# Mix stage: output product and second moments from three passes of split high and low parts

## What was changed

Each operand is split: high = the value written as fp32r, low = value minus high, written as fp32r. A product is high*high + high*low + low*high in fp32r. `wp` is split once, by ACT (high) and DVE (low); `att` per tile by ACT, which already copied it, and DVE; `xn` per tile by ACT (high) and POOL (low). The moments of a tile run three tiles later instead of two, `x2` gets four buffers instead of three, and some buffers move.

```diff
@@ -844,7 +844,7 @@
 
     with ExitStack() as ctx:
         sb, psum, sem = allocators(nc, ctx, "mx")
-        XB, NB = 4, 3
+        XB, NB, XN, BACK = 4, 4, 3, 3
         w_nat, w_turned, keys, cov, mean_x, _, _, _ = staging(ring_all)
 
 
@@ -852,10 +852,15 @@
         wp = spare[:, 0:DC * D].rearrange("p (c e) -> p c e", c=DC)
         xt = [spare[:, (DC + u) * D:(DC + 1 + u) * D] for u in range(XB)]
         at = [spare[:, (8 + u) * D:(9 + u) * D] for u in range(2)]
-        att = [spare[:, (10 + u) * D:(11 + u) * D] for u in range(2)]
+        att = [sb(f"att{u}", [P, D])[:] for u in range(2)]
         x2 = [spare[:, (12 + u) * D:(13 + u) * D] for u in range(NB)]
-        sums = spare[:, 15 * D:16 * D]
-        xn = [sb(f"xn{u}", [P, D]) for u in range(NB)]
+        sums = sb("sums", [P, D])[:]
+        wp_hi = sb("wp_hi", [P, DC, D])
+        wp_lo = sb("wp_lo", [P, DC, D])
+        att_lo = [sb(f"att_lo{u}", [P, D]) for u in range(2)]
+        x_hi = [sb(f"x_hi{u}", [P, D]) for u in range(NB)]
+        x_lo = [sb(f"x_lo{u}", [P, D]) for u in range(NB)]
+        xn = [spare[:, 10 * D:11 * D], spare[:, 11 * D:12 * D], sb("xn", [P, D])[:]]
         ident = sb("ident", [P, P])
         ones = sb("ones", [P, P])
         st = sb("st", [P, 6])
@@ -872,7 +877,12 @@
         x_in = [sem(f"x_in{u}") for u in range(XB)]
         at_made = sem("at_made")
         at_turned = sem("at_turned")
+        wp_hi_made = sem("wp_hi_made")
+        wp_lo_made = sem("wp_lo_made")
         att_made = sem("att_made")
+        att_lo_made = sem("att_lo_made")
+        x_hi_made = sem("x_hi_made")
+        x_lo_made = sem("x_lo_made")
         y_full = sem("y_full")
         x2_made = sem("x2_made")
         stats_done = sem("stats_done")
@@ -938,15 +948,23 @@
                 pool.wait_ge(xn_made, t + 1)
                 wait_count(pool, sums_done, t)
                 if t == 0:
-                    pool.tensor_copy(sums, xn[0][:]).then_inc(sums_done, 1)
+                    pool.tensor_copy(sums, xn[0]).then_inc(sums_done, 1)
                 else:
-                    pool.tensor_tensor(sums, sums, xn[t % NB][:], ALU.add).then_inc(sums_done, 1)
+                    pool.tensor_tensor(sums, sums, xn[t % XN], ALU.add).then_inc(sums_done, 1)
 
             pool.memset(ones[:], 1.0 / (B * TQ)).then_inc(const_done, 1)
+            def low_tokens(t):
+
+                pool.wait_ge(x_hi_made, t + 1)
+                wait_count(pool, cov_done, t - NB + 1)
+                pool.tensor_tensor(x_lo[t % NB][:].bitcast(F32R), xn[t % XN], x_hi[t % NB][:],
+                                   ALU.subtract).then_inc(x_lo_made, 1)
+
             for t in range(NT + 2):
                 if t < NT:
                     gather_heads(t)
                 if t >= 2:
+                    low_tokens(t - 2)
                     add_sums(t - 2)
 
         @block.tensor
@@ -954,7 +972,7 @@
             def turn_attended(t):
                 pe.wait_ge(at_made, t + 1)
 
-                wait_count(pe, att_made, t - 1)
+                wait_count(pe, att_lo_made, t - 1)
                 for d in range(DC):
                     last = pe.transpose(tp[t % 2][:, d * P:(d + 1) * P], at[t % 2][:, d * P:(d + 1) * P], ident[:])
                 last.then_inc(at_turned, 1)
@@ -963,26 +981,39 @@
                 pe.wait_ge(att_made, t + 1)
 
                 wait_count(pe, x2_made, t - 1)
+                if t == 0:
+                    pe.wait_ge(wp_hi_made, 1)
                 for d in range(DC):
-                    last = pe.matmul(yp[t % 2][:], att[t % 2][:, d * P:(d + 1) * P], wp[:, d, :],
-                                     start=(d == 0), stop=(d == DC - 1))
+                    pe.matmul(yp[t % 2][:], att[t % 2][:, d * P:(d + 1) * P].bitcast(F32R), wp_hi[:, d, :].bitcast(F32R),
+                              start=(d == 0), stop=False)
+                if t == 0:
+                    pe.wait_ge(wp_lo_made, 1)
+                for d in range(DC):
+                    pe.matmul(yp[t % 2][:], att[t % 2][:, d * P:(d + 1) * P].bitcast(F32R), wp_lo[:, d, :].bitcast(F32R),
+                              start=False, stop=False)
+                pe.wait_ge(att_lo_made, t + 1)
+                for d in range(DC):
+                    last = pe.matmul(yp[t % 2][:], att_lo[t % 2][:, d * P:(d + 1) * P].bitcast(F32R),
+                                     wp_hi[:, d, :].bitcast(F32R), start=False, stop=(d == DC - 1))
                 last.then_inc(y_full, 1)
 
             def products(t):
-                pe.wait_ge(xn_made, t + 1)
+                pe.wait_ge(x_lo_made, t + 1)
+                hi, lo = x_hi[t % NB], x_lo[t % NB]
                 for a in range(DC):
-                    last = pe.matmul(cp[a][:, a * P:D], xn[t % NB][:, a * P:(a + 1) * P], xn[t % NB][:, a * P:D],
-                                     start=(t == 0), stop=(t == NT - 1))
+                    for one, other in ((hi, hi), (hi, lo), (lo, hi)):
+                        last = pe.matmul(cp[a][:, a * P:D], one[:, a * P:(a + 1) * P].bitcast(F32R),
+                                         other[:, a * P:D].bitcast(F32R),
+                                         start=(t == 0 and other is hi and one is hi),
+                                         stop=(t == NT - 1 and one is lo))
                 last.then_inc(cov_done, 1)
 
             pe.wait_ge(ident_here, 16)
-            for t in range(NT + 2):
+            for t in range(NT + BACK):
                 if t < NT:
                     turn_attended(t)
-                if t >= 2:
-                    products(t - 2)
-                if t == 0:
-                    pe.wait_ge(wp_in, 16)
+                if t >= BACK:
+                    products(t - BACK)
                 if t < NT:
                     output(t)
             pe.wait_ge(const_done, 2)
@@ -995,18 +1026,29 @@
                 act.wait_ge(at_turned, t + 1)
 
                 wait_count(act, y_full, t - 1)
-                act.activation(att[t % 2], tp[t % 2][:], ACT.Copy).then_inc(att_made, 1)
+                act.activation(att[t % 2].bitcast(F32R), tp[t % 2][:], ACT.Copy).then_inc(att_made, 1)
 
             def spread(t):
                 act.wait_ge(stats_done, t + 1)
                 act.activation(sd[:], mv[:, 1:2], ACT.Sqrt, bias=eps[:]).then_inc(sd_done, 1)
 
+            def high_tokens(t):
+                act.wait_ge(xn_made, t + 1)
+
+                wait_count(act, cov_done, t - NB + 1)
+                wait_count(act, x_lo_made, t - NB + 1)
+                act.activation(x_hi[t % NB][:].bitcast(F32R), xn[t % XN], ACT.Copy).then_inc(x_hi_made, 1)
+
             act.wait_ge(const_done, 2)
+            act.wait_ge(wp_in, 16)
+            act.activation(wp_hi[:].rearrange("p c e -> p (c e)").bitcast(F32R), wp.rearrange("p c e -> p (c e)"),
+                           ACT.Copy).then_inc(wp_hi_made, 1)
             for t in range(NT + 1):
                 if t < NT:
                     copy_attended(t)
                 if t >= 1:
                     spread(t - 1)
+                    high_tokens(t - 1)
             act.wait_ge(cov_done, NT)
             act.activation(cov[:, 0, P:D], cp[0][:, P:D], ACT.Copy, scale=2.0)
             for a in (0, 3):
@@ -1015,6 +1057,13 @@
         @block.vector
         def _(vec):
             chain = Chain(vec, dve)
+
+            def low_attended(t):
+                vec.wait_ge(att_made, t + 1)
+
+                wait_count(vec, y_full, t - 1)
+                vec.tensor_tensor(att_lo[t % 2][:].bitcast(F32R), tp[t % 2][:], att[t % 2],
+                                  ALU.subtract).then_inc(att_lo_made, 1)
 
             def normalize(t):
                 vec.wait_ge(x_in[t % XB], 16 * (t // XB) + 16)
@@ -1032,13 +1081,19 @@
                                          op0=ALU.mult, op1=ALU.mult).then_inc(scale_done, 1)
                 vec.wait_ge(scale_done, t + 1)
 
-                wait_count(vec, cov_done, t - NB + 1)
-                wait_count(vec, sums_done, t - NB + 1)
-                vec.tensor_scalar(xn[t % NB][:], x2[t % NB], norm[:, t, 0:1], norm[:, t, 1:2], ALU.mult,
+                wait_count(vec, x_lo_made, t - XN + 1)
+                wait_count(vec, sums_done, t - XN + 1)
+                vec.tensor_scalar(xn[t % XN], x2[t % NB], norm[:, t, 0:1], norm[:, t, 1:2], ALU.mult,
                                   ALU.add).then_inc(xn_made, 1)
 
             vec.memset(eps[:], EPS).then_inc(const_done, 1)
+            vec.wait_ge(wp_hi_made, 1)
+            vec.tensor_tensor(wp_lo[:].rearrange("p c e -> p (c e)").bitcast(F32R), wp.rearrange("p c e -> p (c e)"),
+                              wp_hi[:].rearrange("p c e -> p (c e)"), ALU.subtract).then_inc(wp_lo_made, 1)
+            low_attended(0)
             for t in range(NT):
+                if t + 1 < NT:
+                    low_attended(t + 1)
                 normalize(t)
             vec.wait_ge(cov_done, NT)
             for a in (1, 2):
```

## What the kernel has to compute

```python
x  = x + xattn(layernorm(x), ctx)       # ends in  out @ w_proj   (512 x 512)
xn = layernorm(x)                       # 2048 tokens, 512 wide, no gain or bias
q  = xn @ w_q                           # 512 x 2048
mean = q.mean(tokens); var = q.var(tokens)   # feeds the batch norm of the router
```

## Where the time went without the edit

| what | value |
|---|---|
| time, median of 3 | 2748.74 us |
| profiled execution: its own time, its span | 2749.5 us, 2747.7 us |
| PE, DVE, ACT, POOL busy, whole span | 92%, 68%, 35%, 61% |
| mix stage, first heads scaled to last moments copied | 1200.3 to 1309.6 us |
| in 1230 to 1300 us: PE busy, granted TensorE clock | 69.0 of 70 us, 1.00 |
| same stretch: DVE, ACT, POOL busy | 29.2, 10.1, 24.7 us |
| ACT copy of 512 columns (L998), mean | 597 ns |
| ACT pass over 1024 columns (L722), mean | 1021 ns |
| DVE add of 512 columns (L1024), mean | 691 ns |
| POOL 512 columns: sums (L943), heads (L933), mean | 1264, 1073 ns |
| last tile: xn ends, last moments end on PE | 1305.43, 1307.7 us |

### One profiled run, no edit

How to read it: one execution, slowest core, us unless ns; L and a number is a source line. 1 busy time by engine, 2 the same in 40 slices (tenths; PEclk the granted TensorE clock), 3 DMA queues, 4 the chain that set the end, 5 groups by cost and what they waited for, 6 DMA issues and landing times.

```text
span 2747.7 us, 36866 instructions
## 1 busy us (share of the span) xinstructions
PE 2538.7 (92%) x12522; PEld 1351.0 (49%) x12522; DVE 1860.6 (68%) x5667; ACT 957.6 (35%) x1861; POOL 1682.9 (61%) x1363
## 2 busy tenths in 40 slices
PE   8997999999999999989879999988989988988977
PEld 6885555555555555545544343333433433433333
DVE  4334777777777777714567777777777777777774
ACT  3221455555555555531022222222222222222222
POOL 1110566666666666653147777777777777777774
PEclk9997899999999999999989999999999999999998
DMA  6555021211211112052169999999999999999996
GB/s 208 175 159 135 19 54 37 49 42 37 54 37 46 45 37 54 2 200 78 38 240 382 419 419 412 414 416 410 403 419 415 411 401 415 418 415 404 409 410 280
DMA packets 195495, 647.00 MB, mean 235 GB/s; under 512 B 24600, under 2 KB 26136, under 8 KB 191704
## 3 DMA queue, kind: packets, MB, share of 16 engines
q0 software_dynamic: 147456, 536.94, 48.5%
q1 hardware_dynamic: 47856, 107.77, 13.5%
HBM read 610.48 MB, written 34.13 MB: 235 GB/s over the span
## 4 chain that ended last, share of the span: by engine, by line
PE 18%; POOL 13%; DVE 7%; DMA 7%; issue 6%; ACT 0%; POOLq 0%; DVEq 0%
PE ex_acc L1290 13%; POOL ring_all L1215 13%; DMA ring_all<-table,ex_idx 7%; DVE ring_all L1560 3%; PE ex_sim L1277 3%; DVE ex_pick L1519 1%; DVE ex_hot L1525 1%; DVE ex_hot L1528 0%; DVE ex_sel L1530 0%; PE ex_sim L1227 0%; PE ex_sim L1274 0%; ACT ex_diag L1377 0%; PE ex_acc L1244 0%; PE ex_sim L1244 0%; PE ex_zp L1227 0%
## 5 line engine op out<-in xcount | busy, mean ns | idle before, releaser
L1215 POOL DMA_INDIRECT ring_all<-table,ex_idx x1024 | 983.7, 961 | 400.3 <-issue 331.6
L1290 PE MATMUL ex_acc<-ring_all,ex_diag 128*128 128x512 f32 x2048 | 958.7, 626 | 136.2 <-ACT ex_diag L1377 136.1
L1560 DVE CUSTOM_DVE_ANT_0 ring_all<-ring_all,ex_xn 128x512 f32<-128x512 f32 x1024 | 642.3, 690 | 285.9 <-DMA ring_all<-table,ex_idx 285.6
L571 POOL TENSOR_TENSOR at_pc<-at_pf 128x1024 f32<-128x1024 f32 x256 | 609.3, 2380 | 324.4 <-ACT at_pf L722 324.4
L737 DVE TENSOR_REDUCE at_mpart<-at_m_ps 128x1 f32<-128x512 f32 x978 | 611.7, 683 | 222.3 <-PE at_m_ps L595 218.1
L1290 PEld LDWEIGHTS ex_acc<-ring_all,ex_diag 128*128 128x128 f32 x2048 | 408.1, 201 | 669.1 <-issue 617.1
L722 ACT ACTIVATE at_pf<-at_s_ps 128x1024 f32<-128x1024 f32 x512 | 496.5, 1021 | 449.9 <-PE at_s_ps L623 449.6
L1377 ACT ACTIVATE ex_diag<-ex_ident,ex_coef 128x128 f32<-128x128 f32 x1024 | 313.2, 388 | 298.8 <-DVE ex_coef L1581 293.8
L595 PE MATMUL at_m_ps<-at_ka,at_qa 100*128 100x512 f32 x978 | 378.6, 432 | 5.7 <-DVE at_mpart L742 1.5
L623 PE MATMUL at_s_ps<-at_qa,at_ka 102*128 102x512 f32 x1024 | 321.1, 400 | 0.3 <-ACT at_pf L722 0.2
L644 PE MATMUL at_o_ps<-at_pf,at_vs 128*32 128x256 f32 x4096 | 267.4, 384 | 0.0
(11 more groups left out here) (164 smaller groups left out, 1798.8 us busy)
## 6 DMA issues: line engine op xcount, KB each, us to landing
at_ka<-ka_d SPq DMA_DIRECT2D x96, 256.0 KB
ring_all<-table,ex_idx POOLq DMA_INDIRECT x1024, 6.3
at_qa<-qa_d SPq DMA_DIRECT2D x96, 128.0 KB
ao<-ctx_t SPq DMA_DIRECT2D x8, 1024.0 KB, 7.9
ka_d<-pj_hi SPq DMA_DIRECT2D x32, 256.0 KB, 2.9
ka_d<-pj_lo SPq DMA_DIRECT2D x32, 256.0 KB, 3.5
ao<-x SPq DMA_DIRECT2D x4, 1024.0 KB, 6.9
qa_d<-pj_hi SPq DMA_DIRECT2D x16, 256.0 KB, 2.0
```

What stands on the lines that cost most here:

```text
L571: pool.tensor_tensor(pc[m % PC][:], pf[2 * m % PB][:], pf[(2 * m + 1) % PB][:], ALU.add).then_inc(pair_made, 1)
L1215: pool.indirect_dma_start(ring[g % RG][:, k, :], None, table, bass.IndirectOffsetOnAxis(ap=idx[t % 2][:, n:n + 1], axis=0),).then_inc(rows ...
L1290: last = pe.matmul(acc[u][:], diag[g % 2][k][:], ring[g % RG][:, k, D:EW], start=(g == 0 and k == 0), stop=(g == PH - 1 and k == TOPK - 1))
L1560: chain.mark(vec.tensor_tensor_reduce(down, down, xn[t % NB][:], 1.0, 0.0, ALU.mult, ALU.add, hid[g % 2][:, k:k + 1]))
```

## Expected

The loop through DVE and ACT was taken to bound the tile at 5.2 us; 12.5 us gained less 6 lost (start 3.6, table load 1, end 1.4) left 6.5 less rounding: 2743 us, between 2738.5 and 2749.5.

## Timing with the edit

The edit hardly moved the run time (-0.43%).

The kernel after takes 2736.89 us (median of 7 runs, 2733.46 to 2742.11), the kernel before 2748.74 us: ratio 0.9957, 95% interval 0.9947 to 0.9967, 11.9 us less. I had forecast 2743, between 2738.5 and 2749.5.

The account below looks back on a forecast made before the run.

Parts of the forecast that it names:

- PE's work for a tile: Mix stage: with twelve fp32r output matmuls and three-pass moments, PE needs about 5.1 us a tile instead of 6.03.
- the way to a slower kernel that I had named: Moments on PE: narrow fp32r passes cost as much as 512-column ones; PE needs 5.9 us a tile, time about 2752 us.
- The second loop: DVE and ACT, tile to tile: 0.69 + 3.05 + 0.6 + 0.6 and 0.25 of handovers, about 5.2 us.
- my 12.5: Mix stage: 15 periods at 5.2 us a tile give back 0.83 us each, 12.5 us gained.
- The table load: Start of the mix stage: the loop passes on a 1.3 us table load, before only partly showing; 1 us more lost.
- The start: Mix stage start: w_proj is split first and the first addition of x waits; first x2 comes 3.6 us later.
- The end: Last tile: xn passes ACT (0.6) and POOL (1.2) before moments that are 0.4 shorter; 1.4 us lost.

Follow-up runs that it names:

- the second execution: Profiled execution from the repeat of the whole change with no edit, against the kernel before: 2734.87 us against 2747.44, ratio 0.9952.

## Looking back

### Why the prediction was too small

The main cause of the measured gain: PE sets the pace of the mix stage, and its work for a tile fell from 6.03 to 5.11 us, because three fp32r passes of a product take less of PE than one float32 product (output product 3.43 to 2.81 us, moments 2.16 to 1.95). The two parts add up: with the output product alone split a steady tile took 5.35 us, with the moments alone 5.79, so 0.68 and 0.24 us less, 0.92 together. Over the first tiles and the last one the tile is shorter still, so that the 15 intervals between the additions of x shrank from 90.5 to 73.8 us, 4.92 on average. With the output product alone split, the kernel took 2739.8 us; with the moments alone, 2745.8; with both, 2736.9 and, in a second sample, 2734.9; the kernel before took 2748.7. Of the 16.7 us by which the intervals shrank, 1.2 us are no work of PE: in the profiled execution before, the addition of the fourth tile waited for a store of x2 to land, and no kernel with four buffers of x2 had that wait. The fourth buffer was not tried alone.

I had forecast 2743 us, 5.7 us of gain, and the time fell outside my range. Step by step:

**PE's work for a tile, about 5.1 us, from the column counts and the 0.227 us between fp32r matmuls of 512 columns: right.** It measured 5.11: transposes 0.35, moments 1.95 and output product 2.81 us, where I had 0.44, 1.9 and 2.72. The narrow passes are cheaper than wide ones (256 columns start 0.12 us apart, 128 columns 0.06 to 0.12, at full clock), so the way to a slower kernel that I had named, in which each narrow pass costs as much as a wide one, did not happen.

**The second loop, through DVE's low part of att, the normalization, ACT's high part of xn and its copy of att: there, but it was priced too high.** I put it at 5.2 us and let it set the tile. It measures 4.93 us: with the low*high pass of the moments left out, PE's work for a tile fell by 0.6 us and the tile stopped at 4.93. From start to start in that kernel its parts are 0.61 (low part), 3.17 (normalization, up to ACT's high part), 0.54 (high part) and 0.61 (copy), 4.93 in all. I had added whole durations, 0.69, 3.05, 0.6 and 0.6, which make 4.94 and so were right in sum, and 0.25 of handovers on top. That term is the one that was wrong: the starts hold the handovers already, and neighbours on one engine overlap a little. So PE sets the steady tile, and the tile takes 5.02 us on average over the first 14 intervals instead of 5.2: 2.5 us of the missing gain. By luck the starting point was right: I had taken 15 periods of 6.03 us before the change, and the intervals were 90.5 us, but only because a first interval of 4.8 us made up for the 1.2 us lost to the store.

**The last tile: missed.** I let all 15 intervals take 5.2 us. I charged the first addition of x for standing behind the next tile's low part, but did not see that the last one has no next tile. It comes 3.5 us behind the one before it, not 5.2: 1.7 us more. The two together are the 4.2 us by which the intervals beat my 12.5.

**The table load, 1 us more lost: wrong.** ACT loads the table while it waits for the statistics. After the change it starts at 1215.56 and ends at 1216.84, and the square root starts at 1217.96. It delays nothing.

**The start, 3.6 us: near, but how long PE would run at half clock was not in it.** It measured 4.8 us in one execution and 3.3 in the other. w_proj landed 0.4 and 0.2 us later after the start of the stage than before. From there PE's first product begins 2.4 us later than before in both, after ACT's high part of w_proj and the copy of att. DVE's low part of w_proj, which I had also named, ends just before PE is through its first four matmuls and delays nothing. From its first product to the next transposes PE takes 5.4 and 4.3 us, where a steady tile takes 2.8; the kernel before took 5.3, where a steady tile takes 3.4. It runs these products at 1.2 GHz for most of the way in all three, after it stood idle for w_proj (granted clock over the start 0.58 and 0.66, and 0.71 before). In the second execution the clock was back earlier: its three trains of four matmuls start 1.88, 1.52 and 0.92 us apart, in the first 1.87, 1.84 and 1.70. "TensorE: Matmul & The Clock Gate" of the Trainium skill, in What's actually happening, says of a kernel's start that the same kernel has a different number of slow matmuls from run to run; the start of this stage agrees in these two executions.

**The end, 1.4 us: too low in both executions.** It measured 3.7 and 2.1 us. In the second execution, at full clock, ACT and POOL put 2.0 us between xn and its moments where I had 1.8, a small step of the normalization on DVE took 0.55 us instead of 0.16, and the moments were 0.26 us shorter than before, not 0.4. In the first the clock also fell to half within the last moments (0.84 over the end, 1.00 in the other).

Summed up, the intervals gave 16.7 where I had 12.5 less 1 for the table load, and start and end took 5.4 to 8.5 where I had 5.0. That makes 8.2 to 11.2 us for the stage, against 6.5, which I had rounded down to 5.7. The medians moved by 11.9 and 12.6. What remains, up to about 4 us, lies outside the stage, where profiled executions of kernels with the same code there differ by up to 6.6 us; their cause was not found. My range ended at 10.2 us of gain; with the 4.2 us of the intervals the forecast would have been a gain of 9.9 us, near that edge already.

**The lag: no term of the forecast, but the gain needs it.** I had costed nothing for the moments lagging three tiles. With the lag put back to two and both splits kept, the kernel took 2750.8 us, 14 more than with three: PE waited for POOL's low part in every other tile and two tiles took 11.7 us. The output product's split does not need it: alone, with a lag of two, it took 2739.8 us. The idea that the lag matters only at the ends of the stage fell with the first of these runs. What PE could do with the loop through DVE and ACT opened stays open: with the low*high pass left out and ACT's high part of xn moved one tile back as well, the tile took 8.4 to 8.9 us and the kernel 2784 us, because POOL's queue closed a longer loop.

### What to carry to other kernels

When an engine that sets the pace gets lighter, write down every loop that the orders of the other engines' queues close from one tile to the next, and sum each from starts in the timeline, not from pieces with allowances; the new period is the longest of them. Cost the first and the last tile by themselves: what stands ahead of the first often is absent for the last. A new stage of preparation between a product and its operands can need a longer lag, and moving one item in one in-order queue can close a dearer loop through another.

### What the runs showed that I had not expected

Two executions of one kernel differed by 3.0 us in this stage (101.1 and 98.1) with equal steady tiles, and nearly all of it, 1.3 us in the first 16 us and 1.6 in the last 11, goes with the granted clock. In the kernel whose tile took 8.4 to 8.9 us the granted clock over 112 us of its stage was 0.83, with PE busy 75 of them; behind a wait of 3.7 us for POOL its matmuls of 256 columns started 0.21 us apart, against 0.12 in the kernel after.
